# A mixture-of-experts layer: gate and up products in separate banks, lower rows last, first y by half, third grid later, warming matmuls rearranged

### What does this kernel compute?

```python
h = gelu(x @ W.T + fc_bias + cond + (x @ f / 128) @ f.T / 16)       # 16 x 128 tokens of 128, rank 16
scores = sigmoid(h @ gate_w.T)                                      # 16 experts
topk_score, topk_ids = lax.top_k(scores.T, 256)                     # 256 tokens per expert
xin = h[topk_ids]
up = einsum('ecd,efd->ecf', xin, up_w) + up_b                       # F = 512
g = einsum('ecd,efd->ecf', xin, gw) + gb
eo = einsum('ecf,edf->ecd', silu(g) * up, down_w) + down_b
out = zeros_like(h).at[topk_ids].add(eo * topk_score)
shared = (silu(h @ sh_gate_w.T) * (h @ sh_up_w.T)) @ sh_down_w.T    # SH = 256
result = x + out + shared
```

### What does the change do?

Gate and up products of one chunk now go to different banks. The products start when the high part of the rows is there, and the matmul with the low part comes last in each product. SiLU waits for the gate product alone, the gating for SiLU and the up product. Experts 0 and 1 get their bias, scaling and scatter by halves of 128 rows, as the last expert did already. The third grid moves behind the down products of expert 1, its columns behind the first chunk of expert 2. In the opening, the number and place of warming matmuls (whose results are not used) changes: 8 wide ones and one of half the width, four in the second low-rank product before its semaphore, and 8 in place of 9 behind the first weights.

```diff
...
 C_N = C_NEXT + 3 * STEPS
-WARM = 9
+WARM = 8
...
         w_hi_ready, w_lo_ready, w_lo_first = sem("w_hi_ready"), sem("w_lo_ready"), sem("w_lo_first")
-        gu_ready, silu_ready, act_ready = sem("gu_ready"), sem("silu_ready"), sem("act_ready")
+        gate_ready, up_ready, silu_ready, act_ready = sem("gate_ready"), sem("up_ready"), sem("silu_ready"), sem("act_ready")
         down_ready, y_read, y_done = sem("down_ready"), sem("y_read"), sem("y_done")
+        def products_at(f, n):
+            return bank[4 + (f + 2 * n) % FC][:, n * CAP:(n + 1) * CAP]
+        def in_halves(e):
+            return e < 2 or e == E - 1
+        def halves_to(e):
+            return e + sum(in_halves(i) for i in range(e))
...
             keep_warm(WARM)
-            def low_rank(g):
+            keep_warm(1, bank[7][:, 2 * P:])
+            def low_rank(g, more=0):
...
                     mm = pe.matmul(bank[low_at(g) + n][:, g * P:(g + 1) * P], f, f, start=True, stop=True)
+                for _ in range(more):
+                    mm = pe.matmul(bank[7][:, 2 * P:], nc.const_aps.tensor(1.0, [P, P], BF16),
+                                   nc.const_aps.tensor(1.0, [P, 2 * P], BF16), start=True, stop=True)
                 mm.then_inc(lowrank_ready, 1)
...
             low_rank(0)
-            low_rank(1)
+            low_rank(1, 4)
             pe.wait_ge(weff_ready, 1)
-            keep_warm(9, bank[3][:, 2 * P:])
+            keep_warm(8, bank[3][:, 2 * P:])
             project(0)
...
                 p = e % 2
-                pe.wait_ge(x_lo_ready, e + 1)
+                pe.wait_ge(x_hi_ready, e + 1)
                 if e:
...
                 for f in range(FC):
-                    if e:
-                        pe.wait_ge(act_ready, (e - 1) * FC + (f + 1))
+                    if f >= 2:
+                        pe.wait_ge(act_ready, e * FC + (f - 1))
+                    elif e:
+                        pe.wait_ge(act_ready, (e - 1) * FC + (f + 3))
                     for n in range(2):
                         w = slice(n * F + f * P, n * F + (f + 1) * P)
-                        to = bank[4 + f][:, n * CAP:(n + 1) * CAP]
+                        to = products_at(f, n)
                         pe.matmul(to, w_hi[p][:, w], x_hi[p][:], start=True, stop=False)
-                        pe.matmul(to, w_hi[p][:, w], x_lo[p][:], start=False, stop=False)
-                        mm = pe.matmul(to, w_lo[p][:, w], x_hi[p][:], start=False, stop=True)
-                    mm.then_inc(gu_ready, 1)
+                        mm = pe.matmul(to, w_lo[p][:, w], x_hi[p][:], start=False, stop=False)
+                        if f:
+                            mm = pe.matmul(to, w_hi[p][:, w], x_lo[p][:], start=False, stop=True)
+                            mm.then_inc(up_ready if n else gate_ready, 1)
+                    if f == 0:
+                        pe.wait_ge(x_lo_ready, e + 1)
+                        for n in range(2):
+                            mm = pe.matmul(products_at(0, n), w_hi[p][:, n * F:n * F + P], x_lo[p][:],
+                                           start=False, stop=True)
+                            mm.then_inc(up_ready if n else gate_ready, 1)
                     if behind and f == behind[0]:
...
                 if e:
-                    pe.wait_ge(y_read, e)
+                    pe.wait_ge(y_read, halves_to(e))
                 for f in chunks:
...
             for e in range(1, E):
-                gate_up(e)
-                if e in GROUP_IN:
+                gate_up(e, (0, columns, GROUP_IN[1]) if e == 2 else ())
+                if e in GROUP_IN and e > 1:
                     grid(GROUP_IN[e])
...
                 down(e)
-                if e in GROUP_IN:
+                if e == 1:
+                    grid(GROUP_IN[1])
+                elif e in GROUP_IN:
                     columns(GROUP_IN[e])
...
                     if e >= 2:
-                        act.wait_ge(gu_ready, (e - 1) * FC)
+                        act.wait_ge(up_ready, (e - 1) * FC)
                 act.activation(w_hi[e % 2][:, n * F:(n + 1) * F], wgu_sb[e][:, n * F:(n + 1) * F], ACT.Copy
...
                 if e >= 2:
-                    act.wait_ge(gu_ready, (e - 1) * FC)
+                    act.wait_ge(up_ready, (e - 1) * FC)
                 act.activation(x_hi[e % 2][:], bank[3][:, 0:CAP], ACT.Copy).then_inc(x_hi_ready, 1)
...
                 for f in range(FC):
-                    act.wait_ge(gu_ready, e * FC + (f + 1))
+                    act.wait_ge(gate_ready, e * FC + (f + 1))
                     if e:
                         act.wait_ge(act_ready, (e - 1) * FC + (f + 1))
-                    act.activation(silu[:, f, :], bank[4 + f][:, 0:CAP], ACT.Silu,
+                    act.activation(silu[:, f, :], products_at(f, 0), ACT.Silu,
                                    bias=wgu_sb[e][:, G_GB + f:G_GB + f + 1]).then_inc(silu_ready, 1)
...
                 for c in range(CT):
-                    if e < E - 1:
-                        if c == 0:
-                            act.wait_ge(y_read, e + 1)
-                    else:
-                        act.wait_ge(y_read, e + 1 + c)
+                    if c == 0 or in_halves(e):
+                        act.wait_ge(y_read, halves_to(e) + 1 + c)
                     y = act.activation(y_sb[e % Y_N][:, c, :], y_raw[:, c, :], ACT.Copy,
                                        scale=weight[e % 4][:, c:c + 1])
-                    if c == CT - 1 or e == E - 1:
+                    if c == CT - 1 or in_halves(e):
                         y.then_inc(y_done, 1)
...
                 for c in range(CT):
-                    if c == 0 or e == E - 1:
-                        pool.wait_ge(y_done, e + 1 + c)
+                    if c == 0 or in_halves(e):
+                        pool.wait_ge(y_done, halves_to(e) + 1 + c)
                     pool.indirect_dma_start(out.rearrange("b p c -> (b p) c"),
...
                     dve.wait_ge(silu_ready, e * FC + (f + 1))
+                    dve.wait_ge(up_ready, e * FC + (f + 1))
                     if e >= 2 and f == 0:
                         dve.wait_ge(down_ready, e - 1)
-                    dve.scalar_tensor_tensor(act_sb[e % 2][:, f, :], bank[4 + f][:, CAP:2 * CAP],
+                    dve.scalar_tensor_tensor(act_sb[e % 2][:, f, :], products_at(f, 1),
                                              wgu_sb[e][:, G_UB + f:G_UB + f + 1], silu[:, f, :],
...
                 if e:
-                    dve.wait_ge(y_done, e)
-                if e < E - 1:
+                    dve.wait_ge(y_done, halves_to(e))
+                if not in_halves(e):
                     dve.wait_ge(down_ready, e + 1)
...
                 for c in range(CT):
-                    dve.wait_ge(down_ready, e + 1 + c)
+                    dve.wait_ge(down_ready, e + 1 + (c if e == E - 1 else 0))
                     dve.tensor_tensor(y_raw[:, c, :], down_banks[:, c, 0:P], db_sb[:, e, :], ALU.add
...
                     lower_weights(2, 1)
-                if e in GROUP_IN:
+                if e in GROUP_IN and e > 1:
                     spread_grid(GROUP_IN[e])
-                if 0 < e < E - 2:
+                if 1 < e < E - 2:
                     lower_weights(e + 2, 0)
                 biased(e)
+                if e == 1:
+                    spread_grid(GROUP_IN[1])
+                    lower_weights(3, 0)
                 if e in GROUP_IN:
...
```

### What did one profiled run look like?

The page is one execution under the profiler, slowest core; times in us unless marked ns, Lnnn a source line. Parts: engine busy times, 40 slices in busy tenths (PEclk is TensorE's granted clock), DMA queues, the critical chain, the costliest instruction groups (busy, mean ns, idle before and its releaser), DMA issues.

```text
span 171.9 us, 3385 instructions
## 1 busy us (share of the span) xinstructions
PE 136.6 (79%) x1186; PEld 122.9 (71%) x1186; DVE 110.2 (64%) x324; ACT 93.7 (55%) x253; POOL 88.1 (51%) x72
## 2 busy tenths in 40 slices
PE   8998897799868898896977978778868778869200
PEld 2686796799756698796977878778868778869200
DVE  1235899899986756988769669657657557554200
ACT  3069967667621365575655665566566476545100
POOL 0000000330005673578788787877877887884460
PEclk9999999999999999999999999999999999999955
DMA  3999999999591626313423332323333333331330
GB/s 75 267 385 423 408 402 401 403 405 318 119 286 33 169 54 206 31 15 53 50 32 53 31 50 45 38 47 57 31 51 51 34 46 52 35 49 16 31 31 0
DMA packets 16176, 22.71 MB, mean 132 GB/s; under 512 B 1824, under 2 KB 10784, under 8 KB 16032
## 3 DMA queue, kind: packets, MB, share of 16 engines
q1 hardware_dynamic: 10224, 17.90, 29.2%
q0 software_dynamic: 5632, 4.46, 20.2%
q10 hardware_dynamic: 304, 0.14, 0.3%
HBM read 18.17 MB, written 4.33 MB: 131 GB/s over the span
## 4 chain that ended last, share of the span: by engine, by line
PE 24%; DVE 20%; POOL 16%; issue 15%; DMA 13%; ACT 5%; POOLq 1%; another core or an unknown queue 1%; ACTq 0%; DVEq 0%
POOL out L665 12%; DMA rows_all<-h_and_scores,idx 10%; PE low_banks L478 8%; DVE act L763 5%; POOL rows_all L655 5%; DMA out<-sh_silu,idx 4%; DVE sh_act L740 3%; PE high_banks L293 3%; PE low_banks L447 2%; DVE y_raw L872 2%; PE low_banks L315 2%; DVE cand L778 2%; DVE passed L772 1%; PE high_banks L464 1%; ACT sh_silu L628 1%
## 5 line engine op out<-in xcount | busy, mean ns | idle before, releaser
L655 POOL DMA_INDIRECT rows_all<-h_and_scores,idx x32 | 34.0, 1061 | 25.4 <-DVE idx L848 16.3
L464 PE MATMUL high_banks<-x_hi,w_hi 128*128 128x256 f32 x128 | 37.7, 294 | 0.6 <-issue 0.6
L465 PE MATMUL high_banks<-x_lo,w_hi 128*128 128x256 f32 x128 | 36.2, 283 | 0.0
L466 PE MATMUL high_banks<-x_hi,w_lo 128*128 128x256 f32 x128 | 36.1, 282 | 0.0
L857 DVE SCALAR_TENSOR_TENSOR act<-high_banks,wgu,silu 128x256 f32<-128x256 f32 x52 | 23.6, 480 | 11.0 <-issue 7.2
L665 POOL DMA_INDIRECT out<-sh_silu,idx x16 | 25.6, 1598 | 9.5 <-issue 4.3
L665 POOL DMA_INDIRECT out<-sh_act,idx x16 | 25.5, 1593 | 8.4 <-issue 4.3
L615 ACT ACTIVATE silu<-high_banks,wgu 128x256 f32<-128x256 f32 x52 | 23.2, 467 | 9.7 <-PE high_banks L466 7.7
L478 PE MATMUL low_banks<-wd,act 128*128 128x128 f32 x208 | 25.5, 275 | 0.0
L464 PEld LDWEIGHTS high_banks<-x_hi,w_hi 128*128 128x128 f32 x128 | 24.4, 191 | 1.0 <-issue 0.9
L465 PEld LDWEIGHTS high_banks<-x_lo,w_hi 128*128 128x128 f32 x128 | 24.4, 191 | 0.0
(11 more groups left out here) (137 smaller groups left out, 244.9 us busy)
## 6 DMA issues: line engine op xcount, KB each, us to landing
wgu<-in_wgu SPq DMA_DIRECT2D x13, 516.0 KB, 12.7
wd<-in_wd SPq DMA_DIRECT2D x13, 256.0 KB, 12.4
h_and_scores<-hrow SPq DMA_DIRECT2D x2, 576.0 KB, 5.5
xT_sb<-in_xT SPq DMA_DIRECT2D x4, 256.0 KB, 4.9
db_sb<-in_down_b SPq DMA_DIRECT2D x1, 1024.0 KB, 9.2
out<-first SPq DMA_DIRECT2D x2, 512.0 KB, 5.3
weff<-in_wgu SPq DMA_DIRECT2D x1, 516.0 KB, 12.7
hrow<-in_wgu SPq DMA_DIRECT2D x1, 516.0 KB, 4.0
```

The costliest lines, as they stand in the source:

```text
L464: pe.matmul(to, w_hi[p][:, w], x_hi[p][:], start=True, stop=False)
L465: pe.matmul(to, w_hi[p][:, w], x_lo[p][:], start=False, stop=False)
L466: mm = pe.matmul(to, w_lo[p][:, w], x_hi[p][:], start=False, stop=True)
L655: pool.indirect_dma_start(rows[e % ROWS_N][:, c, :], None, table, bass.IndirectOffsetOnAxis(ap=idx[:, e, c:c + 1], axis=0)).then_inc(gathe ...
```

### How fast was the old version?

| What | Value |
|---|---|
| Median of three runs | 173.71 us |
| The profiled execution's own time, and its span | 173.76 us, 171.9 us |
| Busy: TensorE, VectorE, ScalarE, GpSimd | 79%, 64%, 55%, 51% of the span |
| Scatters (L665), 32 | 1.60 us each on GpSimd |
| Gathers (L655), 32 | 1.06 us each on GpSimd |
| TensorE idle before the transposes of gathered rows (L447) | 14.6 us, 13.3 us of it for gathers |
| Bias of one expert on VectorE, scaling on ScalarE | 0.42 us, 0.69 to 0.70 us for two halves |

### What happened to the run time?

The kernel now needs 2.1% more time.

The changed kernel takes 176.05 us (median of 10 runs, 175.75 to 179.41), beside 173.82 us for the kernel before (10 runs, 172.00 to 176.47): ratio 1.0206, 95% interval 1.0144 to 1.0269. Some executions fall into a slower state, and ratios and intervals compare the fast ones alone, so a ratio is not the quotient of the two medians beside it. The change makes the kernel slower, by about 2%, where 172.0 us had been forecast; whether by more or less than 2% the interval leaves open. The profiled execution took 178.18 us with a span of 176.4 us, against 173.76 us and 171.9 us.

The account below looks back on a forecast made before the run. The prediction took GpSimd's chain of gathers and scatters to bound the kernel from the first scatter on. Gains of 0.5, 0.5, 0.4 and 0.3 us, about 1.7 us in sum, gave 172.0 us, range 169.6 to 173.9 us.

Parts of the forecast that it names:

- Inside a round nothing was counted: Rounds of experts 3 to 15: TensorE's shorter path only makes it wait longer for gathered rows; no gain or loss counted.
- GpSimd sets the pace from the first scatter on: Expert loop: gathers and scatters follow each other with 0.30 us between; two gathers and two scatters take 6.42 us.
- The first scatter comes 1.4 us earlier: Start of the scatter chain, at 67.86 us before: three gains ahead of it, about 0.5, 0.5 and 0.4 us.
- the lower rows: Expert 0's products start 0.56 us after its grid, waiting for these rows; that wait goes, about 0.5 us.
- y by half: Expert 0's output: the first scatter can go after half of the bias and scaling, about 0.5 us.
- The unnamed stall of VectorE: Before the first y, 1.79 us: if fixed, about half of expert 0's gain is lost; if it vanishes, 1.8 us more.
- The warming gives 0.4 us: Opening: fewer warming matmuls, part of them moved into TensorE's gap waiting for VectorE; about 0.4 us.
- The second scatter gains 0.3 us: Expert 1: its y comes earlier without the third grid before it, worth some 0.3 us.
- The strongest way to slower: New waits delay expert 0's or 1's y, or VectorE's operations lengthen gathers by 0.5 us each: 175 us; over 2% slower 0.06.

### Why was the prediction wrong?

The main cause of the slowdown is the new bank placement. With gate and up product of a chunk in different banks, four banks hold two chunks in flight; with both products in one bank they held four. TensorE's third chunk now waits for VectorE's gating of the same expert's first chunk, and VectorE comes to it only after the bias of the expert before and, ahead of four of the experts, after table operations of 1.5 to 1.9 us. The kernel before with nothing but this wait added took 178.57 us (ratio 1.0267), with the banks and their semaphores alone 177.05 us (1.0261), and the changed kernel with the banks put back 173.31 us (0.9985); the kernel before took 173.68 us beside them.

The Trainium skill, in "PSUM — Partial Sum Buffer", section "Terms", counts it as a collision when TensorE writes a bank while ScalarE or VectorE reads or writes it. By that rule, SiLU behind the gate alone needs the up product in another bank. No run here shows a collision.

- **Inside a round nothing was counted, as TensorE would only wait longer.** This is the step that failed. It asked what the change makes shorter and took the path inside a round for slack. It did not place the diff's new wait, on the same expert's gating, on VectorE's stream. TensorE idled 13.3 us for gathered rows over 11 rounds, 1.2 us a round; single waits on the gating are up to 2.4 us, and each is followed by taking turns with SiLU and gating. So from expert 0's first scatter to expert 7's it took 50.71 us and not 45.48 us. From expert 2's to expert 7's, for whose rounds nothing was counted, it took 36.14 us and not 33.21 us.
- **GpSimd sets the pace from the first scatter on, at 6.42 us a round.** Right for the later rounds: from expert 7 to 13 the scatters take 38.59 us, before 38.57 us, though TensorE stands at its products there too, 5.5 us in seven waits. None of these is longer than 0.8 us, where those of experts 0 to 7 reach 2.4 us. In the rounds of experts 0 to 7 GpSimd idled 3.71 us more than in the kernel before, ahead of scatters, and did not set the pace alone.
- **The first scatter comes 1.4 us earlier (0.5 for the lower rows, 0.5 for y by half, 0.4 for the warming).** It came 0.88 us earlier. Expert 0's products no longer wait for the lower rows (0.56 us became 0.03 us). The unnamed stall of VectorE stayed, shorter (1.79 us to 1.28 us), and y began 0.45 us earlier behind it; from there y by half gave the other 0.43 us. The prediction had named the loss of half the gain at expert 0 for a stall fixed in time; the stall neither stayed fixed nor vanished.
- **The warming gives 0.4 us.** It gave 0.03 us, since the projections start at 8.41 us instead of 8.44 us. The sum left out the time of what was added: 1.00 us goes (0.22 us of the first warming, 0.39 us of the warming behind the weights, a gap of 0.39 us), and four matmuls of 0.97 us come. With the old warming the changed kernel took 176.17 us, no different.
- **The second scatter gains 0.3 us, as expert 1's y is earlier.** It came 1.01 us later, because expert 1 is where the new wait first meets the table operations: TensorE stood 2.40 us, and then ran at a granted clock of 0.50 for twelve products, an estimated 1 us more. From first to second scatter it took 7.63 us, before 5.74 us, and 7.44 us with the wait alone added to the kernel before. The later third grid gave no gain there either: with it put back these were 7.23 us, and the kernel took 176.88 us.
- **The strongest way to slower** had named a new order of waits that makes the y of expert 0 or 1 late, or longer gathers beside VectorE's large operations, and a time of 175 us. Both came: y of expert 1 was late, and the twelve gathers up to expert 7 took 1.23 us more. Which wait does it had not been seen, so that slower by over 2% got 6 chances in 100.

The wait and the table operations make the loss together. Moving the two table operations behind the second chunk's gating, with the new banks kept, brought 175.29 us and 47.78 us for the rounds of experts 0 to 7, 2.93 us less than in the changed kernel. GpSimd's idle time in these rounds was then 10.24 us, only 0.38 us above the kernel before, where the changed kernel has 13.57 us. The 2.30 us that were left are its issues: scatters took 2.68 us more than before, the longest of them (2.45 and 2.27 us instead of 1.63 us) beside the moved table operations, and gathers 0.76 us less.

Why the rest of the change, with the banks put back, gains nothing stays open. In that run's trace the transposes of expert 1's gathered rows, which stand ahead of the first y, hold the chain of waits for 1.52 us, before for 0.23 us, and the first scatter is not earlier once the opening is taken off. It also lost 1.5 us between experts 7 and 13, mostly around a spell of low clock.

### What carries over to other kernels?

A buffer placement is a statement about run-ahead: before trading "wait for less" against "more buffers each", count how many chunks fit in flight, and find on the consumer's stream what stands ahead of the operation that frees the first buffer. An added wait can be tested alone, on the old kernel, without the feature that needs it; here the wait alone gave the whole loss. Moving the work ahead of it can help, but look at what that work will then run beside: here it made scatters longer. An engine with idle time in each round is not free to be delayed in the middle of it: compare the longest new wait with the slack of one round, not their sums.

### What did the runs show of the hardware?

Issues of gathers and scatters on GpSimd can take longer beside VectorE's table operations. In the changed kernel a gather issued at 94.69 us, beside a table operation from 94.44 us, took 1.81 us, and one at 109.10 us, beside one from 108.84 us, 1.68 us, where most take 0.98 or 1.02 us. It is not the whole story, as one of 1.78 us at 86.76 us ran beside smaller operations of VectorE.

The opening has two lengths, and the same code can have either. In the trace of the kernel before, the eight projections behind the warming took 1.71 us and the chain of waits passed to ScalarE at 12.56 us; with one wait added far behind the opening it was 12.53 us. With the banks alone, whose opening is the same code, the chain of waits reads:

```profile
6.32 1.18 PE low_banks L297 x9
7.50 0.89 PE low_banks L319 x8
...
10.81 2.18 ACT hT L531 x8
```

The same nine warming matmuls take 1.18 us and not 2.10 us, and the chain passes to ScalarE 1.75 us earlier. The projections pass at two rates, 0.21 and 0.11 us each. That is near the spacing of the products at granted clocks of 0.50 and 1.00 (0.21 and 0.12 us), which suggests half and full clock, although the profile's granted clock reads 1.00 from the start. The 1.75 us are of the size of the steps among the times of one kernel (172.0, 173.8 and 175.4 us among those of before); that the opening makes these steps is not shown. Intervals inside a trace leave the opening out, and so told the theories apart better than the medians did.

TensorE's clock can also fall in rounds that GpSimd paces. With the banks put back, the windows of TensorE read:

```profile
131.00:134.00 3.00, 1.32 (x11) 0.95 0.35 49
134.00:137.00 3.00, 3.00 (x16) 0.50 0.32 46
137.00:140.00 3.00, 3.00 (x27) 0.98 0.09 25
```

Ahead of it TensorE had waited 1.90 us for gathered rows. At 0.50 the round no longer kept up with GpSimd, whose next scatter idled 1.01 us:

```profile
138.01 1.62 POOL L682 DMA_INDIRECT out<-sh_act,idx  x1 [1.01 <-issue]
```

The Trainium skill, in "TensorE: Matmul & The Clock Gate", Part 1, names two states of the clock gate, half rate at 1.2 GHz and full rate at 2.4 GHz. The traces agree: a window inside such a spell reads 0.50 and one away from it 1.00, and those across a change lie between (0.95 and 0.98 here).
